# Buffers for v redistributed and the engine orders replanned in a two-lane macaron kernel

### What is the reference?

```python
def stack(x):                       # 2 layers; x is (4, 1024, 128)
    for l in range(2):
        h = shift_token(x)          # the upper 64 channels come from the token before
        q, k, v = split(h @ wqkv[l], 3)                 # 8 heads of 64
        q, k = l2norm(q) * q_scale[l], l2norm(k) * k_scale[l]
        q, k = rotary_xpos(q, k)
        # windows of 64 queries; keys and values are the window and the one before it
        x = x + local_attention(q, k, v) @ wo[l]
        h = layernorm(shift_token(x)) * ln_g[l] + ln_b[l]
        a, g = split(h @ w1[l] + b1[l], 2)              # 341 columns each
        x = x + (a * gelu(g)) @ w2[l] + b2[l]
    return x

x = x + 0.5 * stack(layernorm(x))
q, k, v = split(layernorm(x) @ W_qkv, 3)                # one head of 128
x = x + causal_softmax(q @ k.T / 128**0.5) @ v
x = x + 0.5 * stack(layernorm(x))
```

### What was edited?

One buffer per lane moves from `v_odd` (4 to 3) to `v_even` (2 to 3). The rules that follow in the plan are changed to fit: `v` of tile m now comes after the `mix` of tile m-2 of its lane (m-3 before), and `v_shift` of tile m after the `mix` of tile m-3 (m-2 before). A number of the plan's costs are other than before, and so are the bias of nearly every stage and `TURN_TABLE`; so the order on every engine is another. The instructions of each stage stay as they are, but for the slot numbers.

```diff
-V_SLOTS, E_SLOTS = 4, 2
+V_SLOTS, E_SLOTS = 3, 3
...
-DELAY = {"PE": 200, "ACT": 210, "DVE": 130, "POOL": 70, "SP": 2400}
+DELAY = {"PE": 200, "ACT": 210, "DVE": 130, "POOL": 70, "SP": 1900}
...
-            add("load_y", s, g, "SP", 100, [old], age)
+            add("load_y", s, g, "SP", 700, [old], age)
...
-        add("i_stats", s, g, "DVE", 1040, source, age)
+        add("i_stats", s, g, "DVE", 1300, source, age)
...
-        add("hi", s, m, "ACT", 370, [("xT", s, m)], age)
-        add("lo", s, m, "DVE", 480, [("hi", s, m)], age)
+        add("hi", s, m, "ACT", 590, [("xT", s, m)], age)
+        add("lo", s, m, "DVE", 640, [("hi", s, m)], age)
...
-        add("v", s, m, "PE", 705, [("lo", s, m), lane("mix", lane3)], age, ["v"])
+        add("v", s, m, "PE", 705, [("lo", s, m), lane("mix", lane2)], age, ["v"])
...
-        add("v_shift", s, m, "SP", 150, [("v_out", s, m), lane("mix", lane2)], age)
+        add("v_shift", s, m, "SP", 1100 if m % TILES else 550, [("v_out", s, m), lane("mix", lane3)], age)
...
-        add("scores", s, m, "PE", 1250, [("qT", s, m), ("kT", s, m), ring_p], age, ["s0", "s1"])
+        add("scores", s, m, "PE", 1260, [("qT", s, m), ("kT", s, m), ring_p], age, ["s0", "s1"])
...
-        add("mix", s, m, "PE", 1350, [("pT1", s, m), ("v_shift", s, m), of("wo", two)], age, ["oT"])
-        add("oT", s, m, OT_ENGINE, 600, [("mix", s, m)], age)
-        add("wo", s, m, "PE", 910, [("oT", s, m)], age, ["y"])
+        add("mix", s, m, "PE", 1130, [("pT1", s, m), ("v_shift", s, m), of("wo", two)], age, ["oT"])
+        add("oT", s, m, OT_ENGINE, 490, [("mix", s, m)], age)
+        add("wo", s, m, "PE", 895, [("oT", s, m)], age, ["y"])
...
-        add("ff_shift", s, f, "SP", 300, [("attend", s, m + i) for i in range(GROUP)] + [over], age)
-        add("ff_stats", s, f, "DVE", 1040, [("ff_shift", s, f), ("ff_norm", *FF[n - 2]) if n >= 2 else None], age)
+        add("ff_shift", s, f, "SP", 3100, [("attend", s, m + i) for i in range(GROUP)] + [over], age)
+        add("ff_stats", s, f, "DVE", 1300, [("ff_shift", s, f), ("ff_norm", *FF[n - 2]) if n >= 2 else None], age)
...
-            add(f"hid{c}", s, f, "DVE", 680, [(f"gelu{c}", s, f), turns["hid"]], age)
+            add(f"hid{c}", s, f, "DVE", 665, [(f"gelu{c}", s, f), turns["hid"]], age)
...
-        add("g_stats", s, g, "DVE", 1040, [("pass_out", s, f), ("g_norm", *G_GROUPS[n - 2]) if n >= 2 else None], age)
+        add("g_stats", s, g, "DVE", 1300, [("pass_out", s, f), ("g_norm", *G_GROUPS[n - 2]) if n >= 2 else None], age)
...
-TURN_TABLE = 3
-BIAS = {"add_k": 1.5, "add_q": 2.5, "attend": -3.75, "down": 3.5, "exp0": 1.5, "exp1": 0.5, "ffT": -1.5,
...
-        "g_v": 3, "g_v_out": 2, "gelu0": 6, "gelu1": 5.5, "gelu2": -2.25, "hi": 3.25, "hid0": -2.75, "hid2": -1.75,
...
+TURN_TABLE = 3.5
+BIAS = {"add_k": 1, "add_q": 5.5, "attend": -4, "down": 4, "exp0": 0.5, "exp1": 1, "ffT": 0.5, "ff_add": 0.25,
...
+        "g_v_out": 0.5, "gelu0": -5, "gelu1": 5.75, "gelu2": -0.5, "hi": 3.25, "hid0": 2.5, "hid1": -0.5,
...
```

More of the change, by code:

```diff
@@ L241, in feed_forward @@
                 old = ("store", s, f - PASS // GROUP) if r else None
-                add("load_x", s, f, "SP", 100, [old], age - 8)
+                add("load_x", s, f, "SP", 700, [old], age - 8)
                 add("pass_out", s, f, "DVE", 620, [("ff_add", s, f), ("load_x", s, f)], age)
@@ L246, in feed_forward @@
                 add("pass_out", s, f, "DVE", 620, [("ff_add", s, f)], age)
-                add("store", s, f, "SP", 100, [("pass_out", s, f)], age)
+                add("store", s, f, "SP", 700, [("pass_out", s, f)], age)
     def global_group(self, s, g, f, age):
@@ L347 @@
 OT_ENGINE = "ACT"
-TURN_TABLE = 3
-BIAS = {"add_k": 1.5, "add_q": 2.5, "attend": -3.75, "down": 3.5, "exp0": 1.5, "exp1": 0.5, "ffT": -1.5,
-        "ff_add": 0.25, "ff_norm": 1.5, "ff_rstd": 4.25, "ff_shift": 2.75, "ff_stats": 0.5, "g_T": -0.75,
-        "g_add": 0.25, "g_exp": -1, "g_k": -5.5, "g_k_out": -3, "g_max": -4.75, "g_mix": -1, "g_nT": -1,
-        "g_norm": 1.75, "g_pT": 2.75, "g_q": -1.25, "g_q_out": -1, "g_rstd": -0.5, "g_stats": -3.75, "g_tp": 0.25,
-        "g_v": 3, "g_v_out": 2, "gelu0": 6, "gelu1": 5.5, "gelu2": -2.25, "hi": 3.25, "hid0": -2.75, "hid2": -1.75,
[L354 to L359, removed]
+TURN_TABLE = 3.5
@@ new lines @@
+BIAS = {"add_k": 1, "add_q": 5.5, "attend": -4, "down": 4, "exp0": 0.5, "exp1": 1, "ffT": 0.5, "ff_add": 0.25,
+        "ff_norm": 3.5, "ff_rstd": -4.25, "ff_shift": -0.25, "ff_stats": -0.5, "g_T": 2, "g_add": -0.75,
+        "g_k": -3.75, "g_k_out": 2.5, "g_max": -4.5, "g_mix": -0.5, "g_nT": 0.75, "g_norm": 0.25, "g_pT": 2.25,
+        "g_q": 5.25, "g_q_out": -2.25, "g_rstd": -2.25, "g_scores": 1.75, "g_stats": 2.75, "g_tp": 4.25, "g_v": 3.5,
+        "g_v_out": 0.5, "gelu0": -5, "gelu1": 5.75, "gelu2": -0.5, "hi": 3.25, "hid0": 2.5, "hid1": -0.5,
+        "hid2": 2.75, "i_norm": -5.75, "i_rstd": -0.25, "i_stats": 1, "inv": 6, "inv_out": -4.5, "inv_sum": -3.5,
+        "k": 1.5, "kT": 4.5, "lo": -0.5, "load_x": -0.75, "max0": -3.75, "max1": 3, "mix": 2.25, "nT": 1.75,
+        "nT_lo": -4, "oT": -5.5, "pT1": -0.75, "pass_out": -1.75, "q": 4, "qT": 2, "rope_k": 0.25, "rope_q": 0.5,
+        "roped": -2, "scale": 3.5, "scores": -1.75, "sq_k": -0.5, "sq_q": 0.5, "store": -3.75, "sums": -0.5,
+        "tk": -0.25, "tp0": 2.25, "tp1": 2, "tq": -2.75, "up0": -2.25, "up1": -2.5, "up2": 1.5, "v": 4.25,
+        "v_out": 1.5, "wo": -0.75, "xT": -3.25}
```

### What did one profiled run look like?

The page is one execution under the profiler, slowest core; times in us unless marked ns, Lnnn a source line. Parts: engine busy times, 40 slices in busy tenths (PEclk is TensorE's granted clock), DMA queues, the critical chain, the costliest instruction groups (busy, mean ns, idle before and its releaser), DMA issues.

```text
span 1531.4 us, 41083 instructions
## 1 busy us (share of the span) xinstructions
PE 1369.2 (89%) x15240; PEld 1119.7 (73%) x15240; DVE 1249.3 (82%) x2664; ACT 1227.3 (80%) x3896; POOL 1043.3 (68%) x768
## 2 busy tenths in 40 slices
PE   2798899999999999899989898999989999998985
PEld 2587777777877777777777776877777777777864
DVE  5887888879887988789778788978997888878682
ACT  2789888877887788788877888887778878998873
POOL 2887688846654777687766778765667558868471
PEclk9999999999999999999999999999999999999998
DMA  5111101101010101112111121100111111111111
GB/s 186 29 36 26 43 22 29 33 22 25 23 30 22 35 22 36 49 30 56 37 29 39 26 57 29 36 19 22 29 25 29 22 29 29 40 32 26 36 29 28
DMA packets 68594, 53.78 MB, mean 35 GB/s; under 512 B 39216, under 2 KB 51888, under 8 KB 68400
## 3 DMA queue, kind: packets, MB, share of 16 engines
q1 hardware_dynamic: 67536, 50.05, 13.7%
q10 hardware_dynamic: 864, 1.12, 0.2%
HBM read 9.20 MB, written 2.10 MB: 7 GB/s over the span
## 4 chain that ended last, share of the span: by engine, by line
PE 31%; DVE 26%; ACT 20%; POOL 9%; issue 6%; SPq 4%; DMA 4%; POOLq 0%; DVEq 0%; ACTq 0%
ACT probs L875 7%; PE bank L763 4%; POOL inv_norm L1146 3%; DMA shifted<-y 3%; DVE norm L1024 3%; DVE rope_a L1032 3%; PE bank L687 3%; DVE rope_a L1017 3%; DVE rope_b L1019 3%; PE bank L737 3%; PE bank L728 2%; POOL rope_a L1138 2%; PE bank L706 2%; DVE neg_max L1038 2%; ACT pT L882 2%
## 5 line engine op out<-in xcount | busy, mean ns | idle before, releaser
L875 ACT ACTIVATE probs<-bank,neg_max 128x128 f32<-128x128 f32 x1024 | 365.8, 387 | 40.2 <-DVE neg_max L1038 38.5
L1138 POOL TENSOR_TENSOR rope_a<-rope_a,rope_b 128x512 f32<-128x512 f32 x256 | 326.0, 1280 | 100.9 <-DVE rope_b L1019 100.8
L1146 POOL TENSOR_TENSOR inv_norm<-norm,minus_half 128x16 f32<-128x16 f32 x128 | 375.6, 2935 | 10.7
L1152 POOL TENSOR_TENSOR probs<-probs,inv_sum 128x1024 f32<-128x1024 f32 x128 | 243.8, 1905 | 178.4 <-DVE inv_sum L1044 178.3
L875 ACT ACTIVATION_READ_ACCUMULATOR probs<-bank,neg_max 128x1 f32 x1024 | 231.5, 226 | 0.0
L1017 DVE TENSOR_TENSOR rope_a<-bank,cos_t 128x512 f32<-128x512 f32 x256 | 174.1, 680 | 29.7 <-ACT squares L845 28.6
L679 PE MATMUL bank<-wqkv_lo,hT_hi 128*128 128x512 f32 x384 | 182.4, 475 | 13.2 <-DVE rope_b L1019 4.1
L1038 DVE TENSOR_REDUCE neg_max<-bank 128x4 f32<-128x512 f32 x256 | 169.8, 681 | 15.6 <-PE bank L706 14.2
L687 PE MATMUL bank<-ident,rope_a 128*128 128x128 f32 x1024 | 149.8, 283 | 28.2 <-DVE rope_a L1032 26.3
L1032 DVE TENSOR_TENSOR rope_a<-rope_a,bank 128x1024 f32<-128x1024 f32 x128 | 154.9, 1210 | 24.6 <-POOL rope_a L1138 13.2
L1019 DVE TENSOR_TENSOR rope_b<-bank,sin_t 128x512 f32<-128x512 f32 x256 | 174.2, 680 | 0.0
(11 more groups left out here) (123 smaller groups left out, 2958.9 us busy)
## 6 DMA issues: line engine op xcount, KB each, us to landing
v_even<-v_odd SPq DMA_DIRECT2D x240, 128.0 KB, 2.3
shifted<-y SPq DMA_DIRECT2D x32, 128.0 KB
shifted<-y SPq DMA_DIRECT2D x32, 112.0 KB
y<-in_x SPq DMA_DIRECT2D x8, 256.0 KB, 5.8
x<-in_x SPq DMA_DIRECT2D x8, 256.0 KB, 5.4
out_x<-x SPq DMA_DIRECT2D x8, 256.0 KB, 3.1
probs<-in_wqkv SPq DMA_DIRECT2D x1, 768.0 KB, 6.5
pT<-in_wqkv SPq DMA_DIRECT2D x1, 768.0 KB, 8.1
```

The costliest lines, as they stand in the source:

```text
L875: ins = act.activation(probs[:, shared_slot("local", s, m), i, :], b[:, c * P:(c + 1) * P], ACT.Exp, bias=neg_max[:, k % RING, i:i + 1], s ...
L1138: pool.tensor_tensor(rope_a[:, k % RING, cols], rope_a[:, k % RING, cols], rope_b[:, cols], ALU.add).then_inc((added_q, added_k)[j], 1)
L1146: pool.tensor_tensor(inv_norm[:, k % RING, :], norm2[:, k % RING, :], minus_half[:, :], ALU.pow).then_inc(inv_norm_ready, 1)
L1152: pool.tensor_tensor(probs[:, slot, :, :], probs[:, slot, :, :], inv, ALU.mult).then_inc(probs_ready, 1)
```

### How fast was the old version?

| what | before |
|---|---|
| median of 3 runs | 1530.45 us (1528.89 to 1534.82) |
| profiled execution: time, span | 1533.16 us, 1531.4 us |
| TensorE matmul busy | 1369.2 us (89%) |
| VectorE busy | 1249.3 us (82%) |
| ScalarE busy | 1227.3 us (80%) |
| GpSimd busy | 1043.3 us (68%) |
| chain that ended last: PE, DVE, ACT, POOL, issue | 31%, 26%, 20%, 9%, 6% |

### What was expected?

TensorE was taken to bound the kernel, 89% busy. The new order would save 9 + 9 us and give 4 us back elsewhere and to the v rule: 1530.5 - 14 = 1516.5, so 1517 us, range 1494 to 1542.

### What happened to the run time?

The kernel now needs 4.4% more time.

| what | before | after |
|---|---|---|
| median | 1531.03 us (1528.89 to 1534.82) | 1597.47 us (1595.41 to 1603.87) |
| ratio, 95% interval | | 1.0436 (1.041 to 1.0462) |
| span of the profiled execution | 1531.4 us | 1601.8 us |
| TensorE: matmul busy, rest of the span | 1369.2, 162.2 us | 1390.0, 211.8 us |
| mean granted clock of TensorE | 0.978 | 0.963 |

The kernel became 4.4% slower. The span grew by 70.4 us: TensorE is idle 49.6 us longer, and its 15240 matmul records, as many as before, are busy 20.8 us longer. (The median before is here of four runs, the three of the earlier table among them.)

A forecast was written before the change was run, and what follows sets the result against it.

The forecast's parts named there:

- TensorE bounds the kernel: Whole kernel: TensorE is 89% busy; between 60 and 1480 us at most 107 us are there to win.
- The relaxed rule: Copy of v to v_even: worth nothing by itself, as no matmul reading v_even is shown waiting for that transfer.
- The tightened rule: v after the mix of m-2: little while two lanes alternate, some 3 us where one lane is in its global phase.
- The new order gains 18 us: TensorE's waits for normed (18.6 us) and rope_a (26.3 us): half and a third saved, 9 + 9 us.
- The way to a slower end: ScalarE's table: exponentials slip between gelu0 and gelu1; 25 more loads, 32 us, half on the path, ending about 1545 us.
- The range: Kernel time 1494 to 1542 us around 1517; chances 0.54 faster, 0.2 within 0.5%, 0.26 slower.

### Why was the prediction wrong?

**The main cause.** The kernel got slower because the biases of the change do not fit its own tightened rule. A set of biases fits a rule if the plan, played with both, packs the engines densely; such a set is found by playing the plan again and again with other biases. The rule that v of a tile comes after the mix two tiles before gives another order on every engine, and the biases that make a dense order under the old rule do not make one under the new. With the buffers and rules put back and the new costs and biases kept, the kernel took 1517.0 us; with rule and biases together it took 1597.5 us; with the rule and the costs kept and only the biases fitted anew, 1505.2 us. The last of these holds v in every tile, like the kernel after, and only the biases differ between 1597.5 and 1505.2 us. So with the new costs neither the missing buffer nor the hold on v is what costs, but the order. With the old costs this is shown in part: the new limits alone took 1624.8 us, and with biases fitted to them 1565.7 us, so 59 of the 90 us lost came back.

**Where the time went.** Of 70.4 us in the span, 49.6 are idle time of TensorE and 20.8 are longer matmuls, with the mean granted clock at 0.963 for 0.978. In the fixed order whatever stands at the head blocks what is behind it, and more stages stand there before their data are ready: the mix waits 20.4 us in all for the turned probabilities (6.2 before, 6.5 with the biases fitted anew), the transposes of q and k wait 42.7 us for the roped values (26.3 and 26.5). These two make 30.6 of the 49.6 us.

Point by point:

- *TensorE bounds the kernel, 107 us in the middle are to be had.* Not refuted as to idle time, but the matmuls' own time is not fixed, which the bound left out. With the change's rules and costs and biases fitted to them, 14.7 us of idle time went (147.5 for 162.2) and 13.1 us of busy time.
- *The relaxed rule, that v is copied to `v_even` only after the mix three tiles before, is worth nothing.* Borne out as far as the plan goes: once v comes after the mix two tiles before, the orders are the same with and without it. No run moved the `v_even` buffer alone. Sync's longest wait does not follow the time: it is 942.1 us in the kernel of 1517.0 us and 822.9 in the one of 1505.2 us, and in neither is TensorE shown waiting for the copy of v.
- *The tightened rule, that v comes after the mix two tiles before, costs some 3 us, 4 with all that is given back elsewhere.* This step failed. In the kernel with the new costs and biases it cost 80.5 us (1597.5 - 1517.0), and with everything else as before, 90 us (1624.8 against 1534.4, the kernel before as measured beside it). The price was looked for in how long v would be held. But a rule of the plan also changes what it picks from then on: one different pick leads to others, and a fitted set of biases loses its fit. A harmless change does the same: with the bias of kT at 2.75 for 2.5, and no rule touched, the kernel took 1617.8 us, 83 us more.
- *The new order gains 18 us: half of the wait for the norm, a third of that for rope_a.* As to the size this was met, but with the old limits only: 1517.0 us against 1534.4, 17.4 us. The terms were not: the two waits went from 18.6 and 26.3 to 15.0 and 18.8 us, 11.1 in place of 18, and matmul busy time, which the sum had left out, fell by 6.9 us; that the size came out is in part luck. The reason given for the gain was sound as to the shifted copy: with the new costs, which plan 5.0 us for it and not 2.7, VectorE's wait for it is 5.3 to 7.7 us in the four kernels that have them, with the old ones 36.2 to 46.4 us in the four others.
- *The way to a slower end is the table of ScalarE, 25 more loads and 1545 us.* There were 18 more (102 for 84), and ScalarE was busy 25.6 us longer. But loads do not decide: the fastest kernel, that with the biases fitted anew, has 98 of them, and the slowest, that with the new limits alone, has 90. The Trainium skill (ScalarE: Activation LUTs, "What ACT_TABLE_LOAD costs") gives about 1283 ns for the load, which these traces show, 1283 ns; to this it adds a drain of about 1380 ns, which these traces do not show. By its sum the 18 loads would be an estimated 48 us of ScalarE. Here 1313 ns pass, in the median, between the instructions on both sides of a load, so 18 loads are 23.6 us, close to the 25.6 us by which ScalarE was busier.
- *The range, 1494 to 1542 us.* It was meant to cover the scatter of a new order. Two single biases changed by a quarter each moved the time by 71 and 83 us. The range was too narrow by far: the measured 1597.5 us is 55 us over its end. The two kernels whose biases fit their rules with the new costs, 1517.0 and 1505.2 us, lie in it; what it had no room for is an order that does not fit.

**What stays open.** The biases of the change fit the old limits better than its own: the plan reckons 1461 us with the old and 1529 us with the new. How they came to be chosen so is not to be seen from kernel or trace. With the old costs and the new limits, biases fitted anew left the kernel 31 us over the one before (1565.7 against 1534.4); whether the hold on v or a poorer fit is behind these 31 us, no run tells. And how much of the gain of the kernel with biases fitted anew over the one with the old limits, 1505.2 against 1517.0 us, is due to the limits and how much to a luckier set of biases, no run tells.

### What carries over to other kernels?

Where a planner turns priorities into fixed engine orders, the priorities are good for exactly the rules and costs that they were fitted to. Take a change of a rule as a new fit, and before pricing the rule itself, price the loss of the old fit: here 71 to 90 us of 1530, for a rule or for a quarter of a point in one bias. The span that the plan itself reckons gives a warning at no cost, if it is read among plans of the same costs: with the new costs it is 1461 us with the old rule and 1529 us with the tightened one, and measured it was 1517.0 and 1597.5 us. Between plans of different costs it misleads: it is 1445 us for the kernel before and 1461 us for the new costs with the old rule, which is the faster of the two. And it is no finer than its scatter: the measured time lies 46 to 69 us above it with the new costs, 86 to 111 us with the old. Long waits of a queue, such as sync's 800 to 1000 us, say nothing until someone is seen waiting behind it.

### What did the runs show of the hardware?

A worse order costs more than its idle time. The same 15240 matmul records are busy 1356.1, 1362.3, 1369.2, 1380.0, 1382.6, 1390.0, 1394.2 and 1396.3 us in the eight kernels, in the same order in which TensorE's idle time grows, from 147.5 to 225.9 us. The mean granted clock falls with it, from 0.981 to 0.959, and busy time times clock is 1330 to 1341 us in all eight, so nearly all of the longer busy time goes with the clock. In the kernel after, TensorE sat idle for 4.25 us while a mix waited for its turned probabilities; 32 score matmuls took 1.04 us just before, at a granted clock of 1.00, and 1.92 us just after, at 0.50. These are the two levels of the clock, 2.4 and 1.2 GHz. The Trainium skill (TensorE: Matmul & The Clock Gate, "Part 1: The HAM clock gate") tells of the same two levels and of the fall after the engine has been idle; the trace agrees. In the kernel after, 20.8 of the 70.4 us, about 30%, are such longer busy time, which a sum of waits alone would miss.
